# A new order within the slot of a top-p attention kernel, with two counts per pair of row tiles instead of three

**Trace summary.** One profiled execution on the slowest core, in us unless ns is written; L12 is line 12 of the kernel. 1 busy time (PEld: TensorE's weight loads), 2 busy tenths in 40 slices (PEclk: granted clock), 3 DMA queues, 4 the chain that ended last, 5 costly groups with the idle time before them and its releaser, 6 DMA issues.

```text
span 2651.2 us, 39835 instructions
## 1 busy us (share of the span) xinstructions
PE 1766.4 (67%) x11872; PEld 1531.0 (58%) x11872; DVE 1895.9 (72%) x4732; ACT 1524.6 (58%) x1218; POOL 1273.5 (48%) x3103
## 2 busy tenths in 40 slices
PE   4757777766677777556875647745677767775747
PEld 1546666656666666446464546634666666664646
DVE  5457777777777777776627877787777777777877
ACT  2566666666666666662284536644666666667512
POOL 0255555555665555660055515542555555656402
PEclk9979888888888888777997868877888888887778
DMA  1333222111122221000053112211221222210111
GB/s 45 105 92 111 60 61 65 57 57 56 57 61 60 61 65 55 1 1 13 16 164 96 52 42 59 62 37 50 62 65 56 60 59 61 63 49 1 39 32 33
DMA packets 160138, 148.43 MB, mean 56 GB/s; under 512 B 17281, under 2 KB 157825, under 8 KB 159873
## 3 DMA queue, kind: packets, MB, share of 16 engines
q1 hardware_dynamic: 159872, 145.49, 19.0%
HBM read 141.23 MB, written 4.19 MB: 55 GB/s over the span
## 4 chain that ended last, share of the span: by engine, by line
issue 45%; POOLq 45%; POOL 6%; DVE 3%; PE 1%; DVEq 1%; ACT 0%
POOLq L207 42%; POOLq L242 2%; POOL stats L238 2%; POOL stats L232 2%; POOL stats L231 1%; PE pv L902 1%; POOLq L350 0%; DVE win L559 0%; PE lg L955 0%; POOL stats L348 0%; DVE cand L562 0%; POOL stats L346 0%; PE aux L891 0%; DVEq L488 0%; DVE e L797 0%
## 5 line engine op out<-in xcount | busy, mean ns | idle before, releaser
L406 ACT ACTIVATE junk<-e,stats 128x4096 uint8<-128x4096 f32 x192 | 712.2, 3710 | 27.5 <-POOL stats L238 16.6
L540 DVE TENSOR_SCALAR_CACHE_REDUCE e<-lg 128x1024 f32<-128x1024 f32 x256 | 308.5, 1224 | 407.3 <-PE lg L861 397.0
L430 ACT ACTIVATE pt<-aux 128x512 f32<-128x512 f32 x512 | 291.1, 592 | 533.1 <-PE aux L891 521.1
L397 ACT ACTIVATE e<-e,stats 128x4096 f32<-128x4096 f32 x64 | 237.4, 3710 | 399.8 <-DVE stats L547 397.1
L891 PE MATMUL aux<-ident,e 128*128 128x128 f32 x2048 | 355.4, 304 | 147.8 <-DVE e L714 147.8
L902 PE MATMUL pv<-xaE,pt 128*128 128x129 f32 x2048 | 314.6, 304 | 127.3 <-ACT pt L430 109.7
L891 PEld LDWEIGHTS aux<-ident,e 128*128 128x128 f32 x2048 | 285.1, 159 | 196.9 <-DVE e L714 157.1
L562 DVE MAX8 cand<-win 128x8 f32<-128x256 f32 x1088 | 382.6, 414 | 21.2 <-issue 1.3
L902 PE MATMUL pv<-hE,pt 128*128 128x129 f32 x2048 | 311.9, 302 | 127.9 <-ACT pt L430 108.2
L874 PE MATMUL sacc<-hE,s_ring 128*128 128x129 f32 x2048 | 312.6, 304 | 99.3 <-DVE xf L688 89.8
L874 PE MATMUL sacc<-xf,s_ring 128*128 128x128 f32 x2048 | 313.2, 305 | 94.0 <-DVE rx_pair L688 85.3
(11 more groups left out here) (202 smaller groups left out, 2266.8 us busy)
## 6 DMA issues: line engine op xcount, KB each, us to landing
s_ring<-in_adj_t SPq DMA_DIRECT2D x1024, 128.0 KB, 2.1
xf_rows<-rx_pair SPq DMA_DIRECT2D x16, 128.0 KB, 2.1
e<-xf_rows SPq DMA_DIRECT2D x1, 2048.0 KB, 8.2
out<-e SPq DMA_DIRECT2D x8, 256.0 KB, 2.3
k_hi<-in_u_t SPq DMA_DIRECT2D x4, 64.0 KB, 3.8
win<-in_w_tt SPq DMA_DIRECT2D x2, 64.0 KB, 2.9
ident<-in_ident SPq DMA_DIRECT2D x1, 64.0 KB, 9.4
win<-in_w_t SPq DMA_DIRECT2D x2, 32.0 KB, 2.7
```

What stands on the lines that cost most here:

```text
L397: last = a_(buf[:], buf[:], ACT.Exp, bias=m["negm"][:, v:v + 1], scale=LS, accum_out=m["z"][:, v:v + 1])
L406: return a_(junk[:], ring(s, 2 * pr + v)[:], ACT.Sign, bias=m[f"t{n}"][:, v:v + 1], scale=-1.0, accum_out=m[f"g{n}"][:, v:v + 1])
L430: a_(pt[i % 2][:], aux[i % 2][:], ACT.Copy).then_inc(tiles_copied, 1)
L540: v_.tensor_scalar(buf[:, CH * c:CH * (c + 1)], lg[i % 2][:], 1.0, None, ALU.mult, ALU.max, accum_out=mx[:, c:c + 1]).then_inc(logits_read, 1)
```

**Starting point.**

| what | value |
|---|---|
| time, median of 3 | 2647.02 us (2643.77 to 2652.75) |
| profiled execution: time, span | 2652.95 us, 2651.2 us |
| VectorE busy | 1895.9 us (72%) |
| TensorE matmul busy | 1766.4 us (67%) |
| ScalarE busy | 1524.6 us (58%) |
| GpSimd busy | 1273.5 us (48%) |
| TensorE granted clock, mean | 0.832 |
| start of the masks of two neighbouring pairs | 705.01 and 775.22 us |
| first and last mask (64 in all, two a pair) | 207.6 and 2542.3 us |

**Reference program.**

```python
def _top_p_attention(X, W1, W2, W3):
    logits = (X @ W1.T @ W2.T) @ (X @ W3.T).T          # 4096 x 4096
    probs = softmax(logits, axis=-1)
    idx = argsort(-probs); sp = take_along_axis(probs, idx); cs = cumsum(sp)
    keep_sorted = cs - sp < 0.9
    A = probs * mask
    return A / A.sum(-1, keepdims=True)
h = relu(layernorm(x)); Xf = Xa = h; R = (adj + I) / rowsum
for n in range(2):
    A = _top_p_attention(Xa, W1, W2, W3)
    Xf = R @ Xf;  Xa = A @ Xa
    Z = Z + Xf @ U1[n].T + Xa @ U2[n].T
out = x + layernorm(h + Z) * ln_g + ln_b
```

**Modification.** VectorE evacuates both tiles of the next pair first, then opens the window of the present pair, searches, does the last `scaled` of the R product between search and the test of its outcome, and masks. ScalarE does exponentials, two counts and the shortfall of one and the same pair, one slot earlier than before, and places its copies of transposed blocks behind them in a fixed pattern of 3, 1, 2, 1, 5, 1 and the rest. The transposed pair is the previous one (before: the one before that). The third threshold and its count are gone, and the formulas of the second threshold and of the window's upper bound are new. TensorE computes all eight logits chunks of the next pair first, with one unit of `propagate` after each, then sixteen times transposes, two units, and `attend`.

```diff
 # GpSimd, per pair
-                    second_threshold(s, p)
-                    third_threshold(s, p)
-                    if p + 1 < PAIRS:
-                        first_threshold(s, p + 1)
-                    window_top(s, p)
+                    first_threshold(s, p)
+                    second_threshold(s, p)
+                    window_top(s, p)
 # GpSimd, window_top: the upper bound
-                op(ts(a, q, SHIFT, None, ALU.mult))
-                op(tt(a, a, t0, ALU.add))
+                op(ts(c, a, 1.0 - SPREAD, SHIFT, ALU.mult, ALU.add))
+                op(ts(a, a, 1.0 + SPREAD, SHIFT, ALU.mult, ALU.add))
+                ...
+                op(tt(a, EULER, a, ALU.pow))
+                op(tt(a, a, t1, ALU.mult))
 # ScalarE, slot p (p from -1)
+                if p + 1 < PAIRS:
+                    exp(s, p + 1, 0)
+                    exp(s, p + 1, 1)
+                    transposed(3)
                     act.wait_ge(t0_ready, gp + 1)
-                    shortfall(s, p, 0)
+                    below(s, p + 1, 0, 0)
+                    transposed(1)
+                    below(s, p + 1, 1, 0).then_inc(g0_ready, 1)
                     transposed(2)
-                    shortfall(s, p, 1).then_inc(f_ready, 1)
+                    shortfall(s, p + 1, 0)
                     transposed(1)
+                    shortfall(s, p + 1, 1).then_inc(f_ready, 1)
+                    transposed(5)
+                    act.wait_ge(t1_ready, gp + 1)
+                    below(s, p + 1, 0, 1)
+                    transposed(1)
+                    below(s, p + 1, 1, 1).then_inc(g1_ready, 1)
-                    ...
-                    act.wait_ge(t2_ready, gp + 1)
-                    below(s, p, 0, 2)
-                    below(s, p, 1, 2).then_inc(g2_ready, 1)
                 transposed(16 - done)
 # VectorE, slot p (p from -1)
-                if ahead:
-                    evacuate(s, p + 1, 0, (0, 1))
-                ...
+                if p + 1 < PAIRS:
+                    evacuate(s, p + 1, 0)
+                    evacuate(s, p + 1, 1)
+                if p >= 2:
+                    attended(s, p - 2)
+                if len(units) == 2:
+                    scaled(s, units[0])
+                def between():
+                    if units:
+                        scaled(s, units[-1])
+                if 0 <= p < PAIRS:
+                    window_open(s, p)
+                    window(s, p, 0)
+                    window(s, p, 1)
+                    settled(s, p, reg, between)
+                    mask(s, p)
 # TensorE, slot p (p from -1)
+                if p + 1 < PAIRS:
+                    for i in range(2 * NCH):
+                        logits(s, p + 1, i)
+                        if i > 0:
+                            propagated(1)
+                for n in range(16 if behind else 0):
+                    transposes(s, p - 1, n)
+                    propagated(2)
+                    if n > 0:
+                        attend(s, p - 1, n - 1)
+                if behind:
+                    attend(s, p - 1, 15)
+                propagated(len(rx))
```

More of the change, by code:

```diff
@@ L32, in top_p_graph_mix @@
     KQ = 10.0
-    SHIFT = 13.0
+    SHIFT = 14.0
+    SPREAD = 0.25
+    WEIGHT = 24.0
+    SLOPE = ((0.5, 0.0), (0.75, -0.5))
     QS = 256.0
@@ L37, in top_p_graph_mix @@
     Z10 = 1.2815516
-    B10 = 1.7549833
     LN_EPS = 1e-5
@@ L84, in top_p_graph_mix @@
         cst = sb("cst", [P, 16])
-        STATS = ("negm", "mu", "z", "f", "g0", "g1", "g2", "hi", "q", "d",
-                  "t0", "t1", "t2", "pw", "npw", "l0", "l1", "lo", "tlo", "thi", "th", "w", "bh", "kq", "bb", "it", "a", "b", "c")
+        STATS = ("negm", "mu", "z", "f", "g0", "g1", "hi", "q", "d", "t0", "t1", "sig", "slope", "l0", "rd", "th",
+                 "tn", "lo", "tlo", "thi", "per", "mid", "gap", "sq", "rt", "rest", "a", "b", "c")
         stats = [sb(f"stats{k}", [P, 2 * len(STATS)]) for k in range(3)]
@@ L113, in top_p_graph_mix @@
         logits_ready, logits_read, max_ready = sems("logits_ready", "logits_read", "max_ready")
-        z_ready, f_ready, g0_ready, g1_ready, g2_ready = sems("z_ready", "f_ready", "g0_ready", "g1_ready", "g2_ready")
-        t0_ready, t1_ready, t2_ready, hi_ready = sems("t0_ready", "t1_ready", "t2_ready", "hi_ready")
+        z_ready, f_ready, g0_ready, g1_ready = sems("z_ready", "f_ready", "g0_ready", "g1_ready")
+        t0_ready, t1_ready, hi_ready = sems("t0_ready", "t1_ready", "hi_ready")
         masked = sem("masked")
@@ L148, in units_before, with rx_units @@
             return 16 * (s * PAIRS + p)
-        RX_UNITS = [[2 * p, 2 * p + 1] if p < FILL else [p + FILL] if p + FILL < PAIRS else []
-                    for p in range(PAIRS + 2)]
+        def rx_units(p):
+            p += 1
+            return [2 * p, 2 * p + 1] if p < FILL else [p + FILL] if p + FILL < PAIRS else []
         block = ctx.enter_context(nc.Block())
@@ L210, in _ @@
             tt, ts = g_.tensor_tensor, g_.tensor_scalar
-            for c, val in enumerate((0.5, 2.718281828459045, -1.0, -0.5, 1.0 / N, LNR, -LNR)):
+            for c, val in enumerate((0.5, 2.718281828459045, -1.0, -0.5, 1.0 / N, LNR, -LNR, 0.98)):
                 g_.memset(cst[:, 2 * c:2 * c + 2], val)
             pool.drain()
-            HALF, EULER, NEG1, NEGH, R_N, POSR, NEGR = (cst[:, 2 * c:2 * c + 2] for c in range(7))
+            HALF, EULER, NEG1, NEGH, R_N, POSR, NEGR, CEIL = (cst[:, 2 * c:2 * c + 2] for c in range(8))
             def rstd(n, cols=slice(2 * T, 3 * T)):
@@ L221, in rstd, with clip @@
                 tt(v, v, NEGH[:, 0:1].broadcast_to([P, v.shape[1]]), ALU.pow).then_inc(ln_rstd, 1)
[L223 to L244, removed]
+            def clip(o, src, lo, hi, ready):
+                for v in range(2):
+                    c_ = slice(v, v + 1)
+                    last = ts(o[:, c_], src[:, c_], lo[:, c_], hi[:, c_], ALU.max, ALU.min)
+                last.then_inc(ready, 1)
+                pool.drain()
             def first_threshold(s, pr):
-                m, bounds, clip = fitted(pr % 3)
-                z, d, t0, q, th, a, b, c = (m[n] for n in ("z", "d", "t0", "q", "th", "a", "b", "c"))
+                m = {n: t_[:] for n, t_ in stat[pr % 3].items()}
+                z, d, t0, sig, a, b, c = (m[n] for n in ("z", "d", "t0", "sig", "a", "b", "c"))
                 pool.wait_ge(z_ready, s * PAIRS + pr + 1)
@@ L257, in first_threshold @@
                 op(ts(a, a, 1.0 / LNR, 1e-6, ALU.mult, ALU.max))
-                op(tt(b, a, HALF, ALU.pow))
+                op(tt(sig, a, HALF, ALU.pow))
                 op(tt(a, a, m["mu"], ALU.add))
-                op(ts(c, b, -Z10, None, ALU.mult))
+                op(ts(c, sig, -Z10, None, ALU.mult))
                 op(tt(a, a, c, ALU.add))
@@ L263, in first_threshold @@
                 op(ts(m["lo"], z, 1.01 * TAIL / N, None, ALU.mult))
-                clip(t0, t0, m["lo"], 0.98, ready=t0_ready)
-                bounds(t0, 0.25, 4.0)
-                op(ts(d, z, TAIL, None, ALU.mult))
[L268 to L284, removed]
-                op(tt(b, b, b, ALU.mult))
[L286 to L326, removed]
@@ L328, in third_threshold @@
-            def third_threshold(s, pr):
-                m, bounds, clip = fitted(pr % 3)
-                pool.wait_ge(g1_ready, s * PAIRS + pr + 1)
[L332 to L341, removed]
-                op(ts(a, q, SHIFT, None, ALU.mult))
-                op(tt(a, a, t0, ALU.add))
-                op(ts(b, m["g2"], N - 40.0, 2.0, ALU.is_ge, ALU.mult))
-                ts(q, q, KQ, None, ALU.mult)
-                for v in range(2):
-                    last = ts(m["hi"][:, v:v + 1], a[:, v:v + 1], b[:, v:v + 1], None, ALU.max)
+                clip(t0, t0, m["lo"], CEIL, t0_ready)
@@ new lines, in first_threshold @@
+                for v in range(2):
+                    c_ = slice(v, v + 1)
+                    ts(m["tlo"][:, c_], t0[:, c_], 0.25, m["lo"][:, c_], ALU.mult, ALU.max)
+                op(ts(m["thi"], t0, 4.0, 0.98, ALU.mult, ALU.min))
+                op(ts(d, z, TAIL, None, ALU.mult))
+                op(tt(m["rd"], d, NEG1, ALU.pow))
+                op(ts(m["th"], t0, 0.5, None, ALU.mult))
+                op(ts(m["tn"], t0, N / 2, None, ALU.mult))
+                op(ts(m["slope"], sig, -SLOPE[s][0], None, ALU.mult))
@@ new lines, in first_threshold, with second_threshold @@
+                op(ts(c, sig, -SLOPE[s][1], None, ALU.mult))
+            def second_threshold(s, pr):
+                m = {n: t_[:] for n, t_ in stat[pr % 3].items()}
+                t0, t1, a, b, c, l0, per = (m[n] for n in ("t0", "t1", "a", "b", "c", "l0", "per"))
+                pool.wait_ge(g0_ready, s * PAIRS + pr + 1)
+                op(tt(b, m["g0"], m["th"], ALU.mult))
+                op(tt(m["tn"], m["tn"], b, ALU.add))
+                op(ts(a, m["tn"], 1e-12, None, ALU.max))
+                op(tt(a, a, NEG1, ALU.pow))
```

(165 more changed lines are left out.)

**After the run.** The edit cost 1.6% of the run time.

The kernel after takes 2690.71 us (median of four executions, 2685.95 to 2691.85), the kernel before 2647.45 us in the same comparison: a ratio of 1.0158 with a 95% interval of 1.0137 to 1.018. It is slower by 43 us.

A forecast was written before the change was run, and what follows sets the result against it. The prediction took a pair's chain of exponentials, thresholds, counts and copies to bound a slot at 66 to 69 us; about 90 us from slots and 30 from fills, against 35 for a retry, led to 2550 us, range 2420 to 2680.

The forecast's parts named there:

- shorter slots: Each of 32 slots of about 70 us falls to 66 to 69 us, 3 us less: about 90 us saved.
- shorter pipeline fills: Two shorter pipeline fills were to save 30 us.
- one more repeat: With one count fewer, about one more retry of the window than the two before, costing 35 us of VectorE.
- VectorE's wait for logits goes away: VectorE's wait for logits, 11 us a slot, ends because TensorE computes logits ahead of the transposes.
- It does not all return: Not all 11 us a slot returns: VectorE waits 6 to 8 us ahead of the mask for the R product.
- The way to be slower: Six more retries at 35 us each outweigh the gain, about 2740 us; slower by over 0.3% had chance 0.17.

**Why the prediction was wrong.**

The prediction was 2550 us, faster; measured were 2690.7 us, slower by 43 us. **The main cause of the slowdown is the repeated windows: four instead of two.** A window is repeated by VectorE when its bound missed the answer in some row of a pair. With the loop kept but no repeat entered, the new kernel takes 2517.4 us, so its four repeats cost 173 us, 43 us each; the two added ones are worth 87 us, twice the loss. The work around them is faster: by the starts of the masks the profiled kernel gains 43 us outside the two added repeats, and without the loop at all, where the rows that a window missed keep all their probabilities, the new kernel takes 2455.9 us and the old one 2489.1 us, 33 us apart. 87 less 43 is the loss that was measured.

**Two steps of the prediction failed, and the one that failed by more is not the repeats.** Its terms were 90 us from shorter slots, 30 us from shorter pipeline fills, and 35 us lost to one more repeat. From 2647 us they give 2562, not 2550, and the measured time is 129 us above that sum. Of these, 77 us are gain that did not come (some 43 us instead of 120) and 52 us are repeats (87 us instead of 35). With the one repeat more that was forecast the kernel would have taken 2690.7 - 43 = 2647 us, no change; with none more, some 2604.

Point by point:

- *VectorE's wait for logits goes away.* Right: 397 us over the span became 43.
- *It does not all return, because the R product ends later than the search and VectorE waits for it 6 to 8 us a slot.* Right in kind and nearly in size: 9.4 us in the slot read, 8.7 us on average over the 24 slots with this wait.
- *A slot falls to 66 to 69 us, 3 us less, some 90 us over 32 slots.* This step failed. A full slot went from 70.9 to 69.2 us, some 1.8 us less, and ended at the upper end of what was forecast; over the 24 full slots that is some 42 us. And the sum took all 32 slots for such slots. The last three of each step have fewer units of R or none, and there the old order came down to 54.8 and 49.3 us (end of step one) where the new one has 61.8 and 59.8: these six slots together lost 23 us. So the slots are worth about 20 us instead of 90. A likely reason is that the alternation of ScalarE and GpSimd now lies in one row and does not get shorter when TensorE has less to do; no run tested it.
- *Two shorter pipeline fills save 30 us.* Measured: 4.9 us to the first mask, 13.1 between the steps and 2.8 at the end, 21 in all.
- *About one more repeat, 35 us.* This step failed too, and it turned a small gain into a loss. There were two more, and each cost 43 us. In the trace a repeat is 42.4 us from start to start: 32 us of window and search, 8 us of 34 small operations and 2.4 us of the test and the load of its outcome. No row gave the number of repeats; it depends on how well a formula fits the rows, and the profile of before could only show the price of one.
- *The way to be slower: six more repeats.* The right mechanism with the wrong threshold. By the prediction's own figures four at 35 us would have outweighed a gain of 120 us; with a gain of some 43 us and 43 us a repeat, two were enough.

What in the change made the repeats: the old kernel with only its third count taken out, in the old order and with the old formulas, repeats 125 times and takes 7816.8 us. Two counts are too few for the old formulas, above all in step two; the new formulas bring that to four, and the count that was saved is paid for by the two that remain above the old number. Whether the new order with a third count would have kept to two repeats was not run. ScalarE's saved passes (64 of 3.7 us, 237 us busy) bring nothing by themselves in the old order: in that run ten full slots without a repeat have a mean of 71.0 us, and 71.1 with the third count.

Whether the wait for the R product is what keeps the gain small was tried in two ways, without the loop (2455.9 us). With the scaling of R behind the mask the time rose to 2504.7 us, because in half of the pairs the mask then met GpSimd's second threshold: slots in which they met took 70.5 us, the others 64 to 66, about as long as without the move. With the R units moved to the front of TensorE's list the time fell to 2406.8 us, and 146 of the 203 us that were gained on the wait for R came back as waits for logits. So the wait is worth about 2 us of a slot and not its 9; what the slot runs into behind it is left open in its parts.

**What to carry to other kernels.**

Where a kernel has a rare path that is taken again when an estimate fails, count how often it runs before and after a change that touches the estimate, and price it: here one repeat is worth 1.6% of the kernel, and two of them outweighed a reordering that was a gain by itself. An instruction count that should be a multiple of the work (272 against 256) shows such a path in the profile at once. A gain per slot is not to be multiplied by all slots: those at the end of a phase, where one kind of work has run out, have another limit, and here they gave back about half of what the full slots had gained. And a wait that leaves one place is not won until the next limit of the loop is known.

**What the runs showed of the hardware.**

The test of a loop that is never entered is not free: VectorE stands between writing the outcome and the mask, 3.3 us in the slot read and 2.75 us on average, 88 us over 32 pairs. With the loop and its branch taken out 62 us (new order) came off the time. It is paid at every pair, whether or not a window has failed: in the run that never repeats VectorE stands 91.9 us there.

GpSimd's small operations are held up while VectorE masks. In the kernel after, GpSimd's operations of 0.2 us take the length of one mask each when they fall under it, L312 in 21 of 32 pairs; the third line below is back at the time that it takes elsewhere:

```profile
826.19 4.21 POOL L312 TENSOR_TENSOR stats<-stats 128x2 f32<-128x2 f32 x1
830.54 4.25 POOL L313 TENSOR_TENSOR stats<-stats 128x2 f32<-128x2 f32 x1
834.93 0.70 POOL L314 TENSOR_TENSOR stats<-stats,cst 128x2 f32<-128x2 f32 x1
```

There they delay the window's bound, for which VectorE waits in two places of the whole span only (17.8 us). With R's scaling moved behind the mask and the mask sooner they delayed the second threshold in half of the pairs, and the kernel lost 49 us; one operation was then held for both masks of a pair, 8.8 us, and why for both is not shown. The Trainium skill, "SBUF — State Buffer", section "SBUF: two separate sides", says that a port pair is shared by VectorE and GpSimd, and that between a VectorE operation with two inputs in SBUF and a GpSimd operation that reads SBUF the one that starts first gets it for the whole instruction, while the other stands. The mask reads the same tile twice, and the trace agrees for the operations above: 4.21 and 4.25 us in GpSimd beside 4.48 us for one mask.
